# One program block for cross-attention, self-attention and experts, with the routing of token groups 0 and 1 written into the last two self-attention steps

**Profiler page.** One profiled execution on the slowest core, in us unless ns is written; L12 is line 12 of the kernel. 1 busy time (PEld: TensorE's weight loads), 2 busy tenths in 40 slices (PEclk: granted clock), 3 DMA queues, 4 the chain that ended last, 5 costly groups with the idle time before them and its releaser, 6 DMA issues. The chain is left out here.

```text
span 1104.8 us, 24755 instructions
## 1 busy us (share of the span) xinstructions
PE 1035.7 (94%) x9672; PEld 841.8 (76%) x9673; DVE 641.3 (58%) x1199; ACT 311.2 (28%) x522; POOL 133.8 (12%) x172
## 2 busy tenths in 40 slices
PE   5879999899999999999999998865999999999996
PEld 5778888688888888888888887534888788788784
DVE  4568887664554546444554555686564665664652
ACT  4333334221111112121122101132353544443432
POOL 0000010000000000000000000201233333333332
PEclk9899999999999999999999999996999999999999
DMA  7000030001100110001100110563454554653433
GB/s 260 11 6 9 5 101 2 3 1 58 39 1 3 58 39 1 1 3 58 39 1 1 39 39 1 183 231 93 128 140 89 165 129 107 169 165 63 91 59 45
DMA packets 45122, 72.72 MB, mean 66 GB/s; under 512 B 6400, under 2 KB 14720, under 8 KB 45056
## 3 DMA queue, kind: packets, MB, share of 16 engines
q1 hardware_dynamic: 28544, 43.53, 11.7%
q0 software_dynamic: 7920, 18.76, 9.1%
q10 hardware_dynamic: 8592, 9.44, 2.7%
HBM read 53.56 MB, written 18.16 MB: 65 GB/s over the span
## 5 line engine op out<-in xcount | busy, mean ns | idle before, releaser
L739 PE MATMUL proj<-xt_hi,sa_wq_hi 128*128 128x512 f32 x256 | 101.7, 397 | 0.0
L740 PE MATMUL proj<-xt_lo,sa_wq_hi 128*128 128x512 f32 x256 | 99.8, 390 | 0.3 <-issue 0.3
L741 PE MATMUL proj<-xt_hi,sa_wq_lo 128*128 128x512 f32 x256 | 99.7, 389 | 0.0
L739 PE MATMUL proj<-sa_wo_hi,sa_ot_hi 128*128 128x512 f32 x240 | 97.5, 406 | 0.0
L740 PE MATMUL proj<-sa_wo_lo,sa_ot_hi 128*128 128x512 f32 x240 | 94.2, 393 | 0.0
L741 PE MATMUL proj<-sa_wo_hi,sa_ot_lo 128*128 128x512 f32 x240 | 94.0, 392 | 0.0
L917 DVE TENSOR_TENSOR sa_qt<-proj,consts 128x512 f32<-128x512 f32 x64 | 44.1, 689 | 84.5 <-PE proj L741 84.5
L925 DVE TENSOR_TENSOR x<-proj,x 128x512 f32<-128x512 f32 x64 | 43.7, 682 | 67.2 <-PE proj L741 67.2
L1748 DVE TENSOR_TENSOR moe_at_lo<-moe_turn,moe_at_hi 128x512 fp32r<-128x512 f32 x35 | 24.1, 689 | 79.5 <-ACT moe_at_hi L1495 79.5
L1389 PE MATMUL moe_gate<-moe_ew,moe_xgt_hi 128*128 128x512 f32 x140 | 57.5, 411 | 4.1 <-DVE moe_half_gelu L1722 2.2
L735 POOL TENSOR_TENSOR rstd<-var,rsqrt_power 128x4 f32<-128x4 f32 x3 | 3.4, 1117 | 472.4 <-DVE var L966 472.4
(11 more groups left out here) (251 smaller groups left out, 2383.7 us busy)
## 6 DMA issues: line engine op xcount, KB each, us to landing
moe_gu_raw<-experts_dram SPq DMA_DIRECT2D x32, 512.0 KB, 4.6
moe_dn_raw<-experts_dram SPq DMA_DIRECT2D x16, 512.0 KB, 5.8
out_dram<-x SPq DMA_DIRECT2D x4, 1024.0 KB, 4.3
x<-x_dram SPq DMA_DIRECT2D x1, 3584.0 KB, 14.7
raw<-aq_dram ACTq DMA_DIRECT2D x3, 1024.0 KB, 5.1
raw<-ao_dram ACTq DMA_DIRECT2D x3, 1024.0 KB, 5.2
xn_dram<-x SPq DMA_DIRECT2D x3, 1024.0 KB, 12.4
raw<-xq_dram ACTq DMA_DIRECT2D x4, 256.0 KB, 6.1
```

Source lines behind the costliest of these rows:

```text
L739: pe.matmul(out, lhs_hi, rhs_hi, start=first, stop=False)
L740: pe.matmul(out, lhs_hi, rhs_lo, start=False, stop=False)
L741: return pe.matmul(out, lhs_lo, rhs_hi, start=False, stop=last)
```

**Old kernel.**

| what | value |
|---|---|
| time, median of 3 runs | 1107.56 us (1105.07 to 1107.97) |
| the profiled execution | 1106.51 us, span 1104.8 us |
| busy: TensorE / VectorE / ScalarE / GpSimd | 1035.7 (94%) / 641.3 (58%) / 311.2 (28%) / 133.8 us (12%) |
| first matmul of the router (chain of waits) | 709.81 us |
| first gather's DMA (chain of waits) | 754.31 us |
| first gate matmul of an expert (chain of waits) | 760.64 us |
| gate matmuls, high x high (costliest groups) | 140, four for each tile, 57.5 us |

**Computes.**

```python
def reference(x, ctx_512, ...):
    x = x + cross_attention(layernorm(x), ctx_512)   # 16 heads of 32, causal
    x = x + self_attention(layernorm(x))             # 16 query heads, 4 key/value heads of 128, 32 tokens per batch
    x = x + ffn(layernorm(x))                        # 8 experts, top 2
    return x                                         # 64 x 32 = 2048 tokens of 512 f32

def ffn(x):                                          # cut
    router_input = x * rsqrt(mean(x * x) + 1e-6) * rsqrt(512) * router_scale
    logits = router_input @ router_logits            # 2048 x 8
    choices = top_2(logits)
    weights = softmax(logits) / sum(softmax(logits) at choices)
    sorted_xs = x[tokens sorted by expert]           # 4096 rows
    gate, up = sorted_xs @ w_gate[expert]            # 512 -> 2 x 512
    rows = (gelu(gate) * up) @ linear[expert] * per_expert_scale[expert]
    return sum over the two choices of weight * row
```

**Change tried.** All stages now lie in one block, and the expert stage's buffers are placed over those of attention instead of beside them. The last two self-attention steps of each engine are written out by hand with pieces of the routing of groups 0 and 1 between their parts, and with the high and low halves of expert 0's gate and up weights. The token list is now built in parts: after group 1 the first two tiles of expert 0 are drawn from groups 0 and 1, after group 2 the third, and the rest after group 3 (`HEAD = (2, 3)`). To keep these slots apart, expert 0's count is raised to at least 256 after group 1 and at least 384 after group 2, with the slots left over pointing at a spare row; the tables have 48 slots instead of 46. Expert 0's first three tiles are written out between the routing of groups 2 and 3, and expert 1's weights are split after them. GpSimd makes part of the one-hot matrices, and each row of them is now an operation of 128 elements instead of one of 512 for four. The root mean square scale is applied after the top two are picked.

The diff is cut to its core. Lines with a plus are of the kernel after; the functions of the expert stage that only moved and changed their buffers are left out.

```diff
--- before.py
+++ after.py
@@ self_attention, tensor: steps @@
-            for g in range(NG - 1):
-                step(LAST - NG + 1 + g, KVH - 1, g, last=g == NG - 2)
+            turn_tokens, router, turn_logits, rank_tokens, invert, rest = following["tensor"](pe)
+            step(LAST - NG + 1, KVH - 1, 0)
+            routed_steps(turn_tokens, router, turn_logits, rank_tokens, invert)
             project_out(LAST, KVH - 1, range(GT), last=True)
+            rest()
@@ mixture_of_experts @@
-        block = ctx.enter_context(nc.Block())
@@ new functions, one engine after the other @@
+        def routed_steps(turn_tokens, router, turn_logits, rank_tokens, invert):
+            i, kvh = LAST - 2, KVH - 1
+            project(i + 1, kvh, 2, (0, 1))
+            values(i)
+            project(i + 1, kvh, 2, (2, 3, 4))
+            turn_tokens(0, (0, 1))
+            project(i + 1, kvh, 2, [5])
+            turn_tokens(0, (2, 3))
+            project_out(i, kvh, [0])
+            pe.wait_ge(mem["turned_out"], 3)
+            turn_values(i + 1)
+            pe.wait_ge(mem["turned_out"], 4)
+            scores(i + 1)
+            project_out(i, kvh, [1])
+            pe.wait_ge(v_out, i + 2)
+            router(0)
+            project_out(i, kvh, [2])
+            pe.wait_ge(s_turned, i + 2)
+            turn_logits(0)
+            project_out(i, kvh, [3])
+            rank_tokens(0)
+            i = LAST - 1
+            project(i + 1, kvh, 3, (0, 1))
+            values(i)
+            project(i + 1, kvh, 3, (2, 3, 4))
+            turn_tokens(1, (0, 1))
+            project(i + 1, kvh, 3, [5])
+            turn_tokens(1, (2, 3))
+            project_out(i, kvh, [0])
+            pe.wait_ge(o_lo, BPT * (i + 2))
+            invert(0)
+            pe.wait_ge(mem["turned_out"], 7)
+            turn_values(i + 1)
+            pe.wait_ge(mem["turned_out"], 8)
+            scores(i + 1)
+            project_out(i, kvh, [1])
+            pe.wait_ge(v_out, i + 2)
+            router(1)
+            project_out(i, kvh, [2])
+            pe.wait_ge(s_turned, i + 2)
+            turn_logits(1)
+            pe.wait_ge(mem["slots_read"], 1)
+            values(i + 1)
+            project_out(i, kvh, [3])
+            rank_tokens(1)
...
+        def routed_step(i, g, round_gate_up, tokens_out, logits_out):
+            copy_vt(i + 1)
+            act.wait_ge(qk_full, 5 * (i + 1))
+            round_gate_up(0, 0, range(2 * g, 2 * g + 1))
+            outputs_high(i, ot_hi)
+            round_gate_up(0, 0, range(2 * g + 1, 2 * g + 2))
+            tokens_out(g)
+            copy_v(i + 1)
+            exponent(i + 1)
+            logits_out(g)
...
+        def routed_projections(i, g, gate_up_low):
+            outputs_low(i, ot_hi, ot_lo)
+            copy_qk(i + 1, [1])
+            gate_up_low(0, 0, range(2 * g, 2 * g + 1))
+            copy_qk(i + 1, [2])
+            normalise3(g, (0, 1))
+            copy_qk(i + 1, [3])
+            normalise3(g, (2, 3))
+            gate_up_low(0, 0, range(2 * g + 1, 2 * g + 2))
+            copy_qk(i + 1, [4])
+            residual(i, g + 1, [0])
...
+            router_weights()
+            step(LAST - NG + 1, KVH - 1, 0)
+            i = LAST - 2
+            copy_qk(i + 1, [0])
+            routed_projections(i, 0, gate_up_low)
+            shift(i + 1)
+            residual(i, 1, [1])
+            normalise(i + 1)
+            residual(i, 1, [2])
+            pick(0)
+            residual(i, 1, [3])
+            i = LAST - 1
+            locate(0)
+            dve.wait_ge(proj_out, 9 * i + 5)
+            moments3(1)
+            copy_qk(i + 1, [0])
+            one_hots(0)
+            routed_projections(i, 1, gate_up_low)
+            mean_squares(early)
+            rows_of_slots(0, None)
+            shift(i + 1)
+            residual(i, 2, [1])
+            normalise(i + 1)
+            residual(i, 2, [2])
+            pick(1)
+            outputs_low(LAST, last_hi, last_lo)
+            residual(i, 2, [3])
+            dve.wait_ge(proj_out, 9 * LAST + 5)
+            moments3(2)
+            locate(1)
+            residual(LAST, NG - 1, [0])
+            below_top(early, 1)
+            at_least_so_many(1, HEAD[0] * P)
+            one_hots(1)
+            residual(LAST, NG - 1, [1])
+            normalise3(2)
+            residual(LAST, NG - 1, [2])
+            combine(early, 1)
+            for t in range(GT - 1):
+                dve.wait_ge(proj_out, 9 * LAST + 6 + t)
+                last_stats(t)
+            residual(LAST, NG - 1, [3])
+            dve.wait_ge(proj_out, 9 * LAST + 9)
+            last_stats(3)
+            rest()
...
+NSLOT = 48
+HEAD = (2, 3)
...
+    ew_hi = (put("moe_ew_hi0", [P, 3 * KC, D], F32R, at="xt_hi", skip=GROUP), put("moe_ew_hi1", [P, 3 * KC, D], F32R, at="x"))
+    ew_lo = (put("moe_ew_lo0", [P, 3 * KC, D], F32R, at="xt_lo", skip=GROUP), put("moe_ew_lo1", [P, 3 * KC, D], F32R, at="wq_hi"))
...
+    VECTOR_HOTS = [[(0, range(SOME))]] * 2 + [[(0, range(SOME)), (1, range(SOME // 2))]] * 2
+    POOL_HOTS = [[(1, range(SOME))]] * 2 + [[(1, range(SOME // 2, SOME))]] * 2
+    def one_hots(eng, g, part, made):
+        if g == 1:
+            eng.wait_ge(inverted, 1)
+        for j, tiles in part:
+            for t in tiles:
+                at = g * SOME + t
+                eng.tensor_scalar(row_hot(g, j)[:, t, :], iota_p, row[:, j, at:at + 1], None, ALU.is_equal).then_inc(made, 1)
+                eng.tensor_scalar(slot_hot(g, j)[:, t, :], iota_c, col[:, j, at:at + 1], token[:, at:at + 1],
+                                  ALU.is_equal, ALU.mult).then_inc(made, 1)
...
+        pool.wait_ge(zero_out, 32)
+        pool.wait_ge(xn_out[0], 16)
+        pool.wait_ge(xn_out[1], 16)
+        pool.wait_ge(weight_out[0], 16)
+        pool.wait_ge(slot_done, 1)
+        gather(0, 2 * SOME)
+        root_of_squares(1)
+        root_of_squares(2)
+        hots(2)
+        following(1, 2 * SOME)
+        pool.wait_ge(xn_out[2], 16)
+        pool.wait_ge(weight_out[1], 16)
+        pool.wait_ge(slot_done, 2)
+        following(2, 3 * SOME)
+        hots(3)
+        for stored in x_out:
+            pool.wait_ge(stored, 16)
+        pool.wait_ge(xn_out[3], 16)
+        pool.wait_ge(weight_out[2], 16)
+        pool.wait_ge(slot_done, 3)
+        pool.wait_ge(table_done, 1)
+        before_last = pool.value_load(table[0:1, LAST_AT:LAST_AT + 1], min_val=2 * E - 2, max_val=NSLOT - 4)
+        following(3)
+        scatter(0)
...
+        def rest():
+            pe.wait_ge(*mem["attention_over"])
+            turn_tokens(2)
+            invert(1)
+            router(2)
+            turn_logits(2)
+            turn_tokens(3)
+            rank_tokens(2)
+            router(3)
+            pe.wait_ge(turned_out, NT)
+            turn_inputs(0)
+            turn_logits(3)
+            pe.wait_ge(gu_lo, CH_GU)
+            project_gate(0, 0)
+            rank_tokens(3)
+            project_up(0)
+            turn_inputs(1)
+            invert(2)
+            project_gate(1, 0)
+            turn_activations(1)
+            project_up(0)
+            turn_inputs(2)
+            pe.wait_ge(dn_lo, CH_DN)
+            project_down(1, 0)
+            invert(3)
+            following(2, 0, 0)
+            count = over_tiles(pe, first, following)
+            turn_activations(count)
+            project_down(count, (E - 1) % 2)
...
+        def rest():
+            exponent(EARLY, 1)
+            tokens_out(2)
+            logits_out(2)
+            tokens_out(3)
+            logits_out(3)
+            act.sem_inc(y_done, 1)
+            inputs_high(0)
+            square_gate(0)
+            tanh(0)
+            inputs_high(1)
+            exponent(MID, 2)
+            exponent(LATE, 3)
+            following(1, 0, 0)
+            following(2, 0, 0)
+            for g in range(XOUT - 1):
+                act.wait_ge(xn_out[g], 16)
+            round_gate_up(1, 1, range(CH_GU))
+            count = over_tiles(act, first, following)
+            activations_high(count)
+            act.wait_ge(y_full, count)
+            act.activation(y_last[:, :], down, ACT.Copy).then_inc(y_last_done, 1)
...
+        def at_least_so_many(g, n):
+            chain(dve.tensor_scalar(earlier[:, (g + 1) * SOME, 0:1], earlier[:, (g + 1) * SOME, 0:1], float(n), None, ALU.max))
+        def rows_of_slots(g, part):
+            dve.wait_ge(inverted, g + 1)
+            if g == 0:
+                chain(dve.tensor_copy(taken[:, :], slots[0]))
+            else:
+                chain(dve.tensor_tensor(taken[:, :], taken[:, :], slots[g], ALU.add))
+            dve.sem_inc(slots_read, 1)
+            if part is None:
+                return
+            chain(dve.tensor_scalar(unused[:, part], taken[:, part], 0.0, spare, ALU.is_ge, ALU.mult))
+            dve.scalar_tensor_tensor(slot_row[:, part], taken[:, part], float(TOK + P), unused[:, part], ALU.add, ALU.add).then_inc(slot_done, 1)
...
+        def rest():
```

(295 more changed lines are left out.)

879 lines of the change are left out of this document (351 added, 528 removed).

**Effect.** Change in run time: +0.2%.

| kernel | median | runs | ratio to before (95% interval) |
|---|---|---|---|
| before | 1107.86 us (1104.76 to 1110.74) | 20 | |
| after | 1109.39 us (1107.7 to 1113.86) | 20 | 1.002 (1.0011 to 1.003) |

The account below looks back on a forecast made before the run. The order of work was taken as the bound, a serial path idling TensorE between 704 and 800 us. Gains of 24.6 + 5 + 3, about 33 us, less 17 us of costs gave 16 us off 1107.6: 1091 us, range 1081 to 1102.

Parts of the forecast that it names:

- Moving routing into attention: Last attention steps: about 10 us of routing for each of two groups moves in, costing about 5 us of stalls altogether.
- About 10 us idle after attention: Attention's end to the fourth tile: some 10 us of idle, with a first wait on the last group's statistics and normalisation.
- VectorE's 50 us as the bound of that stretch: After attention, before the fourth tile: VectorE's routing, table and tile work, about 50 us, against about 46 us of TensorE work.
- Nothing set aside for the tiles after the fourth: Expert tiles after the fourth: the forecast's sum had no gain or cost for them.
- The clock's 5 us: From 740 to 765 us: TensorE's 10.07 us at granted clock 0.52, of which about 5 us would go at full clock.
- Splitting expert 1's weights into halves, 2 us: Expert 1's split, no longer beside the first tile: may cost 2 us.
- A tile more through the padding of expert 0: Expert 0 padded to 256 and 384 slots: one more tile, about 9.5 us, in the slower case (1112 us, chance 0.05).

**Why the prediction was wrong.**

A gain of 16 us, to 1091 us, was predicted; the kernel after took 1109.39 us against 1107.86 (ratio 1.002, 1.0011 to 1.003). Ratios here are to the kernel before, run beside. The main cause is that the 25.8 us won at the first expert tile are spent on waits for gathers that the new program order creates: 14.6 us for two gathers that stand in series with the rest of the routing, and 6.7 us for five later gathers that meet a burst of weight loads. These 21.3 us are more than the 18.4 us by which the forecast missed.

- **Moving routing into attention: right.** It was said that the last two steps of attention would take the routing of groups 0 and 1 for about 5 us of stalls. TensorE is busy 31.64 of the 32 us from 672 to 704 us, where it had been 28.77; there it stood idle for 0.4 us in one piece, and in attention's last output projection for 1.8 us in two. Attention's last addition to `x` starts 13.1 us later (718.08 against 704.98), and from there the first tile's gate result comes 38.9 us sooner (21.8 against 60.7 us).
- **About 10 us idle after attention: the step that failed.** The forecast named one wait for this stretch, for the last group's statistics. TensorE was in fact idle for 25.1 us from 704 to 800 us, as much as the 24.6 us before. The idle time other than for gathers was 10.5 us (3.3 us of it for the last group's sum), so this part was sized about right; the missing terms are the gathers of tiles 2 and 3, with TensorE waiting 5.8 and 8.8 us. A gather of a row also takes its combine weights, so each stands behind a chain: weights on VectorE, a store (1.75 us to landing), 1.9 us more to the gather's issue, the gather. The first took 7.29 us because four loads of 512 KB were issued from 750.9 to 753.4 us, around its own issue at 752.9; with these held back it took 3.55 us and the kernel 1106.89 us (ratio 0.9981). The second was late by order alone (TensorE's wait for it stayed 8.8 us with the loads held back): group 3's inversion (the product that gives its token rows by slot) could start at 757.3 us and started at 765.2, behind steps that waited for the first gather. With the inversion and the weights of group 3 moved ahead, the kernel took 1102.63 us (ratio 0.9952).
- **VectorE's 50 us as the bound of that stretch: wrong.** The forecast set about 50 us of VectorE's work up to the fourth tile against about 46 us of TensorE's. From the end of attention at 718.8 to 784.3 us VectorE was busy for 41.03 of 65.5 us, and it waited too, 3.8, 2.3 and 6.3 us, for what came behind the gathers. The critical thing was a chain that runs through all engines and two stores, and a sum of one engine's work does not see it. VectorE comes into it only once the gathers are mended: with the inversion moved ahead and the loads held back together, tile 3's gather left when VectorE's tables were done, and holding the loads back brought only 0.5 us more.
- **Nothing set aside for the tiles after the fourth: wrong.** The sum had no term for them, though the change also turned the order of the weight loads. Asking for down weights before the next gate and up weights made a burst of six loads at five switches of experts; the five gathers that met one took 6.3 to 7.0 instead of 3.5 us, and tiles 4 to 34 took 5.9 us longer (286.3 against 280.4). With the old order of the loads alone put back, these waits vanished, the same tiles took 278.6 us and the kernel 1101.61 us (ratio 0.994).
- **The clock's 5 us: only partly given back.** About 5 us were to come back from work that had run at a granted clock of 0.52 in the kernel before. After the change it was 0.95, 0.80 and 0.90 from 704 to 740, to 765 and to 800 us. Each long wait for a gather is followed by matmuls at the lower level, 1.2 GHz: after the wait of 5.8 us the first down matmuls start 0.43 us apart and the last ones 0.23 us, so that the twelve take 4.0 us, against 2.7 us at the full clock. The Trainium skill, page "TensorE: Matmul & The Clock Gate", section "Part 1: The HAM clock gate", says that a gate passes a share of the clock's pulses, half or all, set by how busy the array has been; the trace agrees.
- **Splitting expert 1's weights into halves, 2 us: under the mark.** From tile 3 to tile 4, where it now lies, 10.53 us passed instead of 9.25.
- **A tile more through the padding of expert 0: did not happen.** There are 35 tiles in both.

With the loads in their old order, the inversion moved ahead and expert 1's loads held back, all three together, the kernel took 1097.19 us (ratio 0.9898), 11 us under the kernel before. So the idea carried most of the gain that was forecast; how the waits were ordered took it away. In that trace TensorE still waits 4.5 us ahead of group 3's inversion and 3.4 us for tile 3's gather; what these would give back was not tried.

**What to carry to other kernels.**

When work moves ahead of a barrier, don't compare idle sums; write down for each of the first consumers which chain lets it start, through every engine, store and gather, and look in the program order of each engine for a step that waits and has a ready one behind it. Read the order of a load queue as part of the change: a queue that waits for the buffer that comes free last turns spread loads into a burst. A small gather on the critical path should not be issued just behind megabytes of loads. Expect such repairs to overlap: once another chain ends last, a faster gather gives almost nothing.

**What the runs showed of the hardware.**

The median of the 36 gathers of 128 rows was 3.5 us, before and after the change. That of tile 3 took 3.4 to 3.6 us in all five kernels with the change, in three of them with two 512 KB loads issued from 2.9 us ahead of it on. That of tile 2 took 7.1 to 7.4 us in the three kernels where four 512 KB loads were issued from another engine's queue from 2 us ahead of it on. The Trainium skill, page "DMA: Bandwidth & Descriptors", section "Queues, rings and completion order", says that each DMA engine takes packets in turn from the queues that have work for it; the traces agree as far as they go, since the gather is neither held until the loads end (it landed at 760.2 us, the last of the four loads at 761.6) nor untouched by them.

A small store suffers alike: the issue that waits for the 16 KB store of combine weights came 1.8 us behind it alone, and 4.5 us behind it beside such loads.
